# Graph layer and expert layer in one kernel: x loads on GpSimd's queue, routing scores in wider matmuls

**Profiler page.** One profiled execution on the slowest core, in us unless ns is written; L12 is line 12 of the kernel. 1 busy time (PEld: TensorE's weight loads), 2 busy tenths in 40 slices (PEclk: granted clock), 3 DMA queues, 4 the chain that ended last, 5 costly groups with the idle time before them and its releaser, 6 DMA issues.

```text
span 1649.9 us, 29195 instructions
## 1 busy us (share of the span) xinstructions
PE 1525.1 (92%) x9481; PEld 1270.7 (77%) x9481; DVE 1191.5 (72%) x2395; ACT 686.2 (42%) x1365; POOL 650.5 (39%) x729
## 2 busy tenths in 40 slices
PE   6999999998799649999999946999999999999997
PEld 5999999997677338888888835777777777777775
DVE  5666666665488667898888854777777777777775
ACT  3444445453343720000000005666656656656663
POOL 2122112222775013655656434444444444444432
PEclk9999999999899788898898977999999999999999
DMA  8888766632563159889888887766667766765420
GB/s 203 232 196 179 183 175 169 177 106 76 145 204 96 34 173 228 239 249 259 239 225 255 247 243 210 222 216 217 213 213 213 222 202 205 217 211 152 126 56 15
DMA packets 121662, 306.96 MB, mean 186 GB/s; under 512 B 63855, under 2 KB 65557, under 8 KB 114015
## 3 DMA queue, kind: packets, MB, share of 16 engines
q1 hardware_dynamic: 70668, 196.36, 45.7%
q0 software_dynamic: 50848, 108.78, 20.9%
HBM read 220.40 MB, written 138.85 MB: 218 GB/s over the span
## 4 chain that ended last, share of the span: by engine, by line
PE 63%; issue 19%; POOL 6%; DMA 4%; DVE 3%; SPq 1%; POOLq 0%; ACT 0%; DVEq 0%
PE psum L1876 14%; PE psum L1553 12%; PE psum L1554 11%; PE psum L1555 11%; PE psum L1844 7%; PE psum L1874 4%; POOL where_from L618 2%; POOL td L655 1%; POOL xls L651 1%; POOL rstd L607 1%; PE psum L1733 1%; PE psum L1760 1%; PE psum L1692 1%; PE psum L1788 1%; DMA where_from<-row_now,idx_now 1%
## 5 line engine op out<-in xcount | busy, mean ns | idle before, releaser
L1876 PE MATMUL psum<-w_raw,gl 128*128 128x512 f32 x528 | 269.5, 592 | 0.0
L906 ACT ACTIVATE xt_hi<-psum 128x512 fp32r<-128x512 f32 x264 | 150.7, 596 | 239.3 <-PE psum L1844 239.3
L1481 DVE TENSOR_TENSOR xt_lo<-psum,xt_hi 128x512 fp32r<-128x512 f32 x264 | 176.3, 688 | 81.5 <-ACT xt_hi L906 81.3
L1844 PEld LDWEIGHTS psum<-ident,xn 128*128 128x128 f32 x1056 | 126.8, 142 | 96.9 <-issue 68.4
L1592 PE MATMUL psum<-wdx_hi,axt_hi 128*125 128x272 f32 x640 | 190.7, 298 | 6.9 <-DVE wd_lo L1029 4.0
L1494 DVE SCALAR_TENSOR_TENSOR xb<-psum,xb 128x512 f32<-128x512 f32 x264 | 175.9, 686 | 28.5 <-PE psum L1876 28.4
L990 DVE TENSOR_TENSOR axt_lo<-psum,axt_hi 128x500 fp32r<-128x500 f32 x160 | 108.4, 677 | 117.4 <-ACT axt_hi L766 117.4
L1594 PE MATMUL psum<-wdx_hi,axt_lo 128*125 128x272 f32 x640 | 185.0, 289 | 0.0
L1593 PE MATMUL psum<-wd_lo,axt_hi 128*125 128x256 f32 x640 | 179.6, 281 | 0.0
L900 ACT ACTIVATE xn<-xb 128x1024 f32<-128x1024 f32 x132 | 156.1, 1233 | 56.3 <-DMA xb<-rows_x,idx_in 56.3
L1844 PE MATMUL psum<-ident,xn 128*128 128x128 f32 x1056 | 150.0, 275 | 28.3 <-ACT xn L900 27.7
(11 more groups left out here) (277 smaller groups left out, 3803.2 us busy)
## 6 DMA issues: line engine op xcount, KB each, us to landing
w_raw<-in_L_ffn_W SPq DMA_DIRECT2D x140, 256.0 KB, 12.8
cx<-in_x SPq DMA_DIRECT2D x20, 1792.0 KB
rows_x<-cx SPq DMA_DIRECT2D x19, 1806.0 KB
ax<-in_x SPq DMA_DIRECT2D x19, 1792.0 KB
node_table<-trow SPq DMA_DIRECT2D x19, 896.0 KB
node_table<-xld SPq DMA_DIRECT2D x10, 448.0 KB
cx<-in_x SPq DMA_DIRECT2D x20, 208.0 KB
rows_x<-cx SPq DMA_DIRECT2D x19, 209.6 KB
```

What stands on the lines that cost most here:

```text
L1481: dve.tensor_tensor(xt_lo[:, 2 * q:2 * q + 2, :].rearrange("p k n -> p (k n)"), T_R[q % 2], xt_hi[:, 2 * q:2 * q + 2, :].rearrange("p k n ...
L1844: last = pe.transpose(T_R[q % 2][:, TT * k + 128 * s:TT * k + 128 * (s + 1)], xn[s][:, 128 * (2 * q + k):128 * (2 * q + k + 1)], ident[:, :])
L1876: pe.matmul(Y[u], gl2[:, t % 2, rows], w3_raw[:, t % N3, HALF * n:HALF * (n + 1)], start=False, stop=True, skip_group_check=True).then_inc ...
```

**Old kernel.**

| | before |
|---|---|
| time, median of 3 | 1656.98 us |
| profiled execution: time / span | 1652.06 / 1649.9 us |
| TensorE busy | 92% of the span |
| VectorE busy | 72% |
| GpSimd busy | 39% |
| GpSimd in 760:800 us of stage C, busy | 22.87 of 40 us |
| one indirect gather of `agg` / scatter to `lists` | 988 / 1204 ns on GpSimd |
| one scatter of 128 rows to `out` (line 738) | 1015 ns on GpSimd |
| last batch stored / first gather issued / landed | 607.52 / 608.28 / 614.86 us |
| VectorE's starts of line 1281 in the finish loop | 580.05, 583.09, 585.73 us |

**Computes.**

```python
# x: 10000 x 1024 float32, 5000 edges (src, dst) sorted by dst
x = x + gnn(layernorm(x), edges, rms_w, W_down, Wl, Wr, att, W_up)
#   gnn: xl, xr = (rms(x) @ W_down) @ Wl, ... @ Wr
#        e = att . leaky(xl[src] + xr[dst]); p = exp(e - segment_max(e))
#        out = segment_sum(p / denom * xl[src]);  return out @ W_up    # 256 -> 1024
y = layernorm(x)
scores = y @ expert_tokens.T            # 8 experts
idx = top_k(scores, 2)
x = x + sum_i expert_mlp_i(y) * mean(idx == i)
```

**Modification.**

1. Loads of x for stage C are issued by GpSimd, no longer by SyncE. Groups 0 and 1 are issued once the carry is computed, group 2 once all masks are built, group 3 between the first two sets of gathers, 4 and 5 after them, and each later group g + 4 at the end of GpSimd's turn g, when the store of group g - 2 is done.
2. The masks have 2 buffers in place of 8: eight of the ten are built inside the finish loop, where two were before.
3. The scores take 16 matmuls of 16 columns a group (high rows and low rows, each by high and low weights side by side) in place of 24 of 8; VectorE adds the two halves with one more instruction.

```diff
-            def load_cx(g):                                   # SyncE
-                for rows in (slice(0, SPLIT), slice(SPLIT, P)):
-                    sp.dma_start(cx[g % NCX][rows, :, 0:D],
-                                 x_g[g, rows, :].rearrange("p (j d) -> p j d", j=J)).then_inc(cx_loaded[g % NCX], 16)
...
-            load_cx(0)
...
             sp.wait_ge(rows_stored, 32 * NB)
-            sp.wait_ge(agg_loaded[0], 16 * J)
-            for g in range(1, NCX):
-                load_cx(g)
...
-                if 1 <= g and g + NCX - 1 < NG:
-                    sp.wait_ge(x1_put[(g - 1) % 3], 32 * ((g - 1) // 3 + 1))
-                    load_cx(g + NCX - 1)
...
+            pool.wait_ge(b_lsb, 2)
+            load_cx(0)
+            load_cx(1)
+            pool.wait_ge(b_sb, NB)
+            load_cx(2)
             pool.wait_ge(map_loaded, 16)
             pool.wait_ge(rows_stored, 32 * NB)
             gather_rows(0)
+            load_cx(3)
             gather_rows(1)
+            load_cx(4)
+            load_cx(5)
             for g in range(NG):
...
                 if g >= 1:
                     enlist(g - 1)
+                if 2 <= g and g + NCX - 2 < NG:
+                    pool.wait_ge(x1_put[(g - 2) % 3], 32 * ((g - 2) // 3 + 1))
+                    load_cx(g + NCX - 2)
...
-            for b in range(NSM):                              # VectorE
-                same_segment(b)
+            same_segment(0, 0)
+            same_segment(1, 1)
...
-                if isinstance(b, int) and b + NSM < NB:       # in finish(b, par)
-                    same_segment(b + NSM)
+                if has_batch(b, 2):
+                    same_segment(b + 2, par)
...
             def sum_score(g):
                 dve.wait_ge(c_scm, g + 1)
-                dve.tensor_tensor(score[:, :, :], s0[:, g, :, :], SC[0:P, 0:J * NE].rearrange("p (j e) -> p j e", j=J),
-                                  ALU.add).then_inc(c_score, 1)
+                both = SC[0:P, 0:J * 2 * NE].rearrange("p (j v e) -> p j v e", j=J, v=2)
+                dve.tensor_tensor(score[:, :, :], s0[:, g, :, :], both[:, :, 0, :], ALU.add).then_inc(c_half, 1)
+                dve.wait_ge(c_half, g + 1)
+                dve.tensor_tensor(score[:, :, :], score[:, :, :], both[:, :, 1, :], ALU.add).then_inc(c_score, 1)
...
                     for m in range(KH):                       # TensorE, in scores(g)
-                        last = product(SC[0:P, NE * j:NE * (j + 1)],
-                                       (aggt_hi[:, g % 2, m, rows], aggt_lo[:, g % 2, m, rows]),
-                                       (m2_hi[:, m, :], m2_lo[:, m, :]), m == 0, m == KH - 1)
+                        for n, left in enumerate((aggt_hi, aggt_lo)):
+                            last = pe.matmul(SC[0:P, 2 * NE * j:2 * NE * (j + 1)], left[:, g % 2, m, rows], m2[:, m, :],
+                                             start=m == 0 and n == 0, stop=m == KH - 1 and n == 1,
+                                             skip_group_check=True)
```

More of the change, by code:

```diff
@@ L56 @@
 NX, NI, AHEAD = 8, 16, 5
-NCX, NSM = 6, 8
+NCX = 6
 NR, N3 = 4, 4
@@ L114, in build @@
         (wr_hi, wr_lo, tok_c, s0, neg_half, rmsw, tie, pair_mask,
-         tri, not_before, ones, base, bcap, summing, m2_hi, m2_lo, from_idx, tok_id, score, rank, sel, slot,
+         tri, not_before, ones, base, bcap, summing, m2, from_idx, tok_id, score, rank, sel, slot,
          t_col, dup_mask, dup_rest, scat_idx, row_of_edge, idx_now, row_now, atb) = run_of(
@@ L121, in build @@
             ("not_before", [P, P + 3], F32R), ("ones", [128, 128], F32R), ("base", [P, PAIRS], F32R),
-            ("bcap", [P, PAIRS], F32), ("summing", [128, NE], F32), ("m2_hi", [128, KH, NE], F32R),
-            ("m2_lo", [128, KH, NE], F32R), ("from_idx", [128, NG, J], I32), ("tok_id", [P, NG, J], I32),
+            ("bcap", [P, PAIRS], F32), ("summing", [128, NE], F32), ("m2", [128, KH, 2 * NE], F32R),
+            ("from_idx", [128, NG, J], I32), ("tok_id", [P, NG, J], I32),
             ("score", [P, J, NE], F32), ("rank", [P, J, NE], F32), ("sel", [P, J, NE], F32),
@@ L202, in build @@
         tot, rden, lsb, carry, sums_end = run_of(
-            at_wr,
+            at4,
             ("tot", [P, CB, H], F32), ("rden", [P, CB, H], F32), ("lsb", [NC, HV], F32), ("carry", [NC, HV], F32))
-        smat, smat_end = run_of(at4, ("smat", [P + 1, NSM, CB, P], F32))
-        assert sums_end <= at_wr + 2 * KH * HID * 4
+        smat, smat_end = run_of(at_wr, ("smat", [P + 1, 2, CB, P], F32))
+        assert smat_end <= at_wr + 2 * KH * HID * 4
         cx3, cx4, agg, aggt_hi, aggt_lo, cx5, c_end = run_of(
@@ L223, in build @@
         xn = [xn0, xn1]
-        assert c_end <= at4 - J * ROW * 4 and smat_end <= at_cx0 and edges_end + NI * NS * 4 <= at0 and xn_end <= at0, (c_end, at_cx0, edges_end, xn_end, at0)
+        assert c_end <= at4 - J * ROW * 4 and sums_end <= at_cx1 and edges_end + NI * NS * 4 <= at0 and xn_end <= at0, (c_end, at_cx0, edges_end, xn_end, at0)
         assert origin + max(late_end, b_end, r_end) <= nc.sbuf_usable_end, (a_end, b_end, r_end, nc.sbuf_usable_end - origin)
@@ L281, in build @@
         c_bn, c_aggr, c_var, c_rstd, c_nb = sem("c_bn"), sem("c_aggr"), sem("c_var"), sem("c_rstd"), sem("c_nb")
+        c_half = sem("c_half")
         c_score, c_route, c_oh = sem("c_score"), sem("c_route"), sem("c_oh")
@@ L662, in _, with load_cx @@
             pool.memset(zmat[:, :, :], 0.0).then_inc(b_zsel, 1)
+            def load_cx(g):
+                for rows in (slice(0, SPLIT), slice(SPLIT, P)):
+                    pool.dma_start(cx[g % NCX][rows, :, 0:D],
+                                   x_g[g, rows, :].rearrange("p (j d) -> p j d", j=J)).then_inc(cx_loaded[g % NCX], 16)
             def gather_rows(g):
@@ L1148, in routing_weights @@
                 product = M2[:, 0:KH * NE].rearrange("p (m e) -> p m e", m=KH)
-                dve.tensor_copy(m2_hi[:, :, :], product).then_inc(m2_split, 1)
+                dve.tensor_copy(m2[:, :, 0:NE], product).then_inc(m2_split, 1)
                 dve.wait_ge(m2_split, 1)
-                dve.tensor_tensor(m2_lo[:, :, :], product, m2_hi[:, :, :].bitcast(F32), ALU.subtract
+                dve.tensor_tensor(m2[:, :, NE:2 * NE], product, m2[:, :, 0:NE].bitcast(F32), ALU.subtract
                                   ).then_inc(m2_split, 1)
@@ L1255, in _, with same_segment @@
                 weigh(b)
[L1257 to L1261, removed]
+            def same_segment(b, par):
+                wait(dve, b_num, b - 1)
+                dve.tensor_tensor(smat[:, par, :, :],
+                                  dst_row[:, bass.ds(CB * P * b, CB * P)].rearrange("p (c e) -> p c e", c=CB),
+                                  dst_col[:, bass.ds(CB * b, CB)].unsqueeze(2).broadcast_to([P + 1, CB, P]),
                                   ALU.is_equal).then_inc(b_sb, 1)
-            for b in range(NSM):
-                same_segment(b)
+            same_segment(0, 0)
+            same_segment(1, 1)
             dve.wait_ge(b_l, 1)
@@ L1288, in finish, with has_batch @@
                                   ALU.mult).then_inc(b_out, 1)
+            def has_batch(b, more):
+                return not isinstance(b, int) or b + more < NB
             for par in range(2):
@@ L1744, in segment_sums @@
                 for q in range(CB):
-                    last = pe.matmul(bank[4 * par + q][0:P, 0:HV], smat[:, b % NSM, q, :],
+                    last = pe.matmul(bank[4 * par + q][0:P, 0:HV], smat[:, par, q, :],
                                      xls[0:P + 1, bass.ds(CB * b + q, 1), :].rearrange("p c d -> p (c d)"),
```

**Effect.** Change in run time: -0.76%.

The changed kernel takes 1640.42 us (median of 9 runs, 1630.85 to 1646.01), the kernel before 1652.51 us (9 runs, 1648.09 to 1662.54). The ratio is 0.9924, with a 95% interval of 0.9901 to 0.9946: faster by about 12 us. The profiled span went from 1649.9 to 1638.7 us.

A forecast was written before the change was run, and what follows sets the result against it. The prediction took TensorE to set stage C's pace, with VectorE's own work limiting the gain. It summed 21 us won in stage C less 7 us lost in the finish loop and first gathers to 14 us gained: 1643 us, range 1626 to 1662.

The forecast's parts named there:

- TensorE sets the pace: In stage C, TensorE is busy for all of 40 us, VectorE for 35.67, idling 1.89 us a group behind it.
- the earlier x brings nothing: Loading x earlier was to gain nothing itself, since VectorE waits for no load.
- The gain in stage C: Stage C was to give 17 to 35 us, taken as 21, from shorter scores and less lost clock.
- less lost clock: In stage C, a score run a third shorter may lose less clock: at most 9% of 17.1, 1.5 us a group.
- the forecast's price for the scores: In stage C, 16 columns cost the same as 8; eight fewer matmuls save 0.84 us a group, 17 us over 20.
- the forecast's own sum for VectorE: VectorE's work in a stage C group, 15.2 us plus about 0.1, lets only 1.8 us of the savings through.
- The start: Finish loop and first gathers were to lose 7 us: 3 for six more masks, 4 for x loads until gathers land.
- The other side: In stage C, GpSimd's loads at 6 us or stalling, or late x, make a group 18 us: 1682 us; slower chance 0.16.
- A pace of 18 us a group: Stage C's feared group time if GpSimd's loads cost 6 us or stall, or x comes late; kernel ends at 1682 us.

The follow-up runs named there:

- a fifth: The changed kernel with groups 1 and 2 of x loaded behind the first and second set of gathers, against the kernel before: 1656.42 us, ratio 1.0024.

**Why the prediction was right, and where its reasons were not.**

**The number.** 1643 us was forecast, in a range of 1626 to 1662, and 1640.42 measured. The sum was 21 us won in stage C less 7 lost ahead of it; by the two profiles the change won 7.4 us in stage C and 10.9 behind it, and lost 5.3 ahead of it. One term was far too large and one was missing, and that they nearly cancel is luck.

**The main cause.** The change gains 12 us because it does two things that are each worth nothing alone: the shorter scores speed the stage up, and the loads of x moved to GpSimd let the stores keep up with it. With the 16 score matmuls alone the kernel took 1655.18 us (ratio 0.9998), with x on GpSimd's queue alone 1654.36 us (ratio 1.0008). In the kernel before, SyncE issued a load of x only when the store it had issued last had landed: it spent 243.5 us in that wait, took 18.1 us a turn, and at the end had stores to send for groups long finished. Faster scores did not speed up that turn (18.0 us with the scores alone): VectorE then waited 18.7 us for x, mostly in the last groups, and the last store took 32.16 us to land. Loads on another engine's queue freed the stores (38.1 to 27.2 us from the last score to the first expert rows), but cost 6.8 us at the start, measured with the old scores. The waiting order by itself was the fault and not the queue: with the load tied one store further back, on the same queue, the kernel took 1648.27 us, and with the scores as well 1612.84 us (ratio 0.9760).

**"TensorE sets the pace."** This is the step that failed. In the kernel before it was true of each group (40 of 40 us busy) and not of the stage's end, which the stores set. The forecast also said that the earlier x brings nothing since VectorE waits for no load. VectorE indeed waited for none, before or after. But the forecast looked at who waits for loads, and not at what loads wait for, and so missed the 10.9 us behind the stage.

**The gain in stage C.** Forecast: 17 to 35 us, taken as 21, from eight fewer matmuls and less lost clock. The step in time of a 16-column matmul was as forecast (0.103 us against 0.105). The clock did rise: over 640 to 920 us it was 0.89 before and 0.90 with x moved alone, 0.94 with the scores alone and 0.97 in the changed kernel. But the stage won only 7.4 us, and the scores about 1.2 us more in the first group. The rest was lost to gathers: GpSimd's queue now held 2 MB of x for each group between them, they took 13.8 us to land in place of 7.0, and TensorE waited 27.0 us for them. With those loads on ScalarE's queue and nothing else moved the stage took 301.7 us in place of 320.7. So the forecast's price for the scores was sound and what it left out were the waits: where neither gathers nor loads of x stood in the way (the scores, with SyncE's load tied one store further back) the stage won 32.3 us, inside the forecast's 17 to 35, and most groups took 15.3 us, the forecast's own sum for VectorE (15.2 and 0.1). The Trainium skill, page "DMA: Bandwidth & Descriptors", section "Queues, rings and completion order", says that each DMA engine goes round between the queue rows it has work for, a packet at a time. The traces fit that: the gathers took 13.8 us with x ahead of them in their own queue and 9.3 us with it in another. With the old scores they took 9.4 us behind x in their own queue, so the queue alone does not set the figure; why the slower pace spares them stays open. The forecast had seen gathers queue behind x for the first ones only.

**The start.** Forecast: 7 us, of which 3 for six more masks on VectorE's path in the finish loop and 4 for x against the stores. Measured: 6.8 us with x moved and the old scores. In the changed kernel the finish loop's last store landed 6.94 us after its issue in place of 2.58, which is 4.4 us. In the kernel before a batch took 3.04 us of VectorE's time with a mask and 2.64 without: 0.40 us a mask and 2.4 for six, and with the 4.4 that is the 6.8.

**The other side.** GpSimd was feared to spend 4 us and more on a load of 500 rows; it spent 1.39 us, and was at 28.82 of 40 us. A pace of 18 us a group was feared too: six of the 19 steps between groups did take 18.1 to 19.6 us in the changed kernel (before, four took 18.0 to 18.8), and the mean was 16.9. VectorE waited for no x in any of them; TensorE waited for gathers, 13 times and at most 3.6 us.

**What to carry to other kernels.**

A stage that is bound by one engine can still end by another chain: before pricing a faster engine, ask the queue that stores its results what it waited for. If it waited for its own stores and not for the engine, the gain may be taken back, by late loads and at the end, and the order of two waits may be worth more than the faster engine. Large plain transfers are better kept out of the queue that carries the small gathers of the critical engine, above all at a fast pace (TensorE's waits were 4.1 us with the old scores and 27.0 with the new); where they must be there, as many as fit should go ahead of the gathers, in a stretch where the queue is idle.

**What the runs showed of the hardware.**

- A DMA share near 1.00 was no limit: at 1.02 the engines moved 263 GB/s (changed kernel, 800 to 840 us), at 1.00 they moved 293 (720 to 760 us), and at 1.01 329 in the fastest kernel. The share alone did not say that a stage was full.
- A matmul with 125 weight columns stepped at 0.103 us with 16 moving columns and 0.105 with 8: the eight further columns were free here. No other width was run.
- Over 640 to 920 us the three kernels with 24 such matmuls a group had a mean granted clock of 0.89, 0.90 and 0.90, and four with 16 had 0.94 (the scores alone), 0.97, 0.97 and 0.98; a fifth, in which a gather held TensorE for 29.5 us, had 0.91; 0.50 would be 1.2 GHz, 1.00 is 2.4 GHz. After an idle of 2.73 us the long matmuls took 0.63 us in place of 0.39.
- GpSimd issued a plain load of 2 MB in two instructions of 1.39 us together, hardly more than the 1.0 us of one gather of 125 rows. The larger cost of moving it there was in how late the gathers landed, not in the engine's time.
